# A fused patch-embedding, attention and mixture-of-experts kernel: first attention group overlapped with tokenization, chunk steps reordered

### What does this kernel compute?

```python
# 64 images of 128x128 -> 64 sequences of 64 patches (4096 tokens), 128 channels, float32
x = _unfold_patches(inputs)
g = _noisy_linear(x, W1_w, ...)                 # 256 -> 128
x = g * tanh(softplus(g)) * _noisy_linear(x, W2_w, ...)
h = _pos_encoding(x @ W3_w.T + W3_b)

def attention(x):                               # x = _layernorm(h)
    qkv = (x @ W_qkv).reshape(b, t, HD, 2, H)   # 8 heads of 16; q is also k
    score = -(qsq[..., :, None] + qsq[..., None, :] - 2.0 * dots)
    a = jnp.sqrt(jnp.sum(q * q, axis=(2, 3), keepdims=True))
    x_norm = jnp.sqrt(jnp.sum(x * x, axis=-1))
    bmax = jnp.max(x_norm, axis=1)              # per sequence
    attn = softmax(100.0 * score / (a * bmax + 1e-10))
    return concat_heads(attn @ v) @ W_proj + b_proj
h = h + attention(_layernorm(h))

def ffn(x):                                     # 32 experts, top 2, x = _layernorm(h)
    sel_val, sel_idx = top_k(sigmoid(xt @ expert_sel.T), 2)
    hid = relu(einsum('td,edh->teh', xt, keys))
    return einsum('teh,te,ehv->tv', hid, w, values)
out = h + ffn(_layernorm(h))
```

### What was edited?

The attention's small buffers no longer lie over the gate's buffer; the expert stage's buffers do. With that, the transpose, q/v projection and norms of attention group 0 stand among the last three tokenization steps, in banks of their own. The first layer norm's last step (`ln1_apply`) of groups 3 to 7, and the statistics of groups 5 to 7, move into the attention loop. The norm maxima are taken in three pieces (8, 12 and 12 tiles) and not two. In the chunk loop the steps of one round are transpose n+1, first matmul n, second matmul n-1; before, they were first matmul n, transpose n+1, second matmul n.

```diff
+    NORMS = ((0, 8, 1, 0), (8, 12, 7, 0), (20, 12, 0, P))   # first tile, tiles, bank, column
...
-            for n in range(GROUPS + 1):
-                if n < GROUPS:
-                    gate_in(n)
-                if n >= 1:
-                    gate_log(n - 1)
-                if n < GROUPS:
-                    gate_exp(n)
-                if n >= 1:
-                    gate_recip(n - 1)
-                if n < GROUPS:
-                    gate_square(n)
-                if n >= 3:
-                    ln1_apply(n - 3)
...
-            act.wait_ge(S["m_u"], GROUPS - 1)
-            e_xT(0)
-            ln1_apply(GROUPS - 2)
-            for q in range(2):
-                e_sq(0, q)
-            for q in range(2):
-                e_q(0, q)
-                e_v(0, q)
+            for n in range(GROUPS - 1):
+                gate_in(n)
+                if n >= 1:
+                    gate_log(n - 1)
+                gate_exp(n)
+                if n >= 1:
+                    gate_recip(n - 1)
+                gate_square(n)
+                if 3 <= n <= 5:
+                    ln1_apply(n - 3)
+                if n == 5:
+                    e_xT(0)
+            e_sq(0, 0)
+            e_sq(0, 1)
+            e_q(0, 0)
+            e_q(0, 1)
+            gate_in(GROUPS - 1)
+            e_v(0, 0)
+            gate_log(GROUPS - 2)
+            e_v(0, 1)
+            gate_exp(GROUPS - 1)
+            gate_recip(GROUPS - 2)
             e_a(0)
-            ln1_apply(GROUPS - 1)
+            gate_square(GROUPS - 1)
             e_aT(0, 0)
             e_aT(0, 1)
+            gate_log(GROUPS - 1)
             e_bT(0)
+            gate_recip(GROUPS - 1)
             for g in range(GROUPS - 1):
                 nxt, old = True, g >= 1
                 if old:
@@ -556,6 +574,8 @@
                     e_sel(g - 1)
                 if nxt:
...
                 if nxt:
                     e_bT(g + 1)
+                if g + 3 < GROUPS:
+                    ln1_apply(g + 3)
...
             for n in range(5, CHUNKS):
-                f_h(n)
                 if n + 1 < CHUNKS:
                     f_xT(n + 1)
-                f_y(n)
-                store_chunk(n)
+                f_h(n)
+                f_y(n - 1)
+                store_chunk(n - 1)
+            f_y(CHUNKS - 1)
+            store_chunk(CHUNKS - 1)
 
...
                     dve.tensor_copy(keyc[:, n % KR, t:t + 1, :], keys_sb[:, bass.ds(e, 1), :]).then_inc(S["keys_copied"], 1)
 
+            for n in range(GROUPS - 1):
+                gate_min(n)
+                if n >= 1:
+                    gate_inner(n - 1)
+                if n >= 2:
+                    ln1_add(n - 2)
+                if n >= 3:
+                    ln1_shift(n - 3)
+                if n >= 1:
+                    gate_out(n - 1)
+                if n >= 2:
+                    ln1_stats(n - 2)
+                if n == 4:
+                    seq_norms(0)
+                if n == 5:
+                    seq_norms_out(0)
+            gate_inner(GROUPS - 2)
             d_v(0)
+            gate_min(GROUPS - 1)
+            ln1_add(GROUPS - 3)
             d_cx(0)
-            ln1_shift(GROUPS - 1)
+            gate_inner(GROUPS - 1)
             d_cc(0)
+            gate_out(GROUPS - 2)
             d_bT(0)
+            seq_norms(1)
+            gate_out(GROUPS - 1)
+            ln1_add(GROUPS - 2)
+            seq_norms_out(1)
+            ln1_shift(4)
             for g in range(GROUPS - 1):
                 nxt, old = True, g >= 1
...
                     d_v(g + 1)
+                if g == 0:
+                    ln1_add(GROUPS - 1)
+                if 1 <= g <= 3:
+                    ln1_shift(g + 4)
...
+                if g == 3:
+                    seq_norms_out(2)
+                if g == 1:
+                    ln1_stats(GROUPS - 1)
                 if nxt:
                     d_bT(g + 1)
+                if g == 0:
+                    ln1_stats(GROUPS - 3)
+                    ln1_stats(GROUPS - 2)
                 if old:
...
+                if n == GROUPS - 1:
+                    pe.wait_ge(S["bm_dve"], 2)
...
             def t_s(g, p):
 
+                if g == 0:
+                    pe.wait_ge(S["m_gi"], GROUPS - 1 + p)
+                    if p == 0:
+                        pe.wait_ge(S["m_gate"], GROUPS)
+                    else:
+                        pe.wait_ge(S["h_done"], GROUPS - 1)
...
-            for n in range(GROUPS + 2):
-                if n < GROUPS:
-                    linear(n)
+            for n in range(GROUPS - 1):
+                linear(n)
                 if n >= 2:
                     embed(n - 2)
-                if n == GROUPS // 2 + 2:
+                if n == 4:
                     t_n2(0)
-                if n == GROUPS // 2 + 3:
+                if n == 5:
                     t_bm(0)
-                if n == GROUPS:
                     t_x(0)
-
-            pe.wait_ge(S["m_gate"], GROUPS - 1)
-            pe.wait_ge(S["bm_dve"], 1)
-            t_qv(0)
+                if n == 6:
+                    t_qv(0)
+            linear(GROUPS - 1)
+            embed(GROUPS - 3)
             t_a2(0)
             t_at(0, 0)
             t_at(0, 1)
+            t_n2(1)
             t_bt(0, 0)
             t_bt(0, 1)
+            embed(GROUPS - 2)
             for g in range(GROUPS - 1):
                 nxt, old = True, g >= 1
                 if old:
@@ -1256,6 +1317,8 @@
                     t_count(LAST.index(g - 2))
                     t_before(LAST.index(g - 2))
                 t_s(g, 0)
...
             for n in range(5, CHUNKS):
-                f_m1(n)
                 if n + 1 < CHUNKS:
                     f_tp(n + 1)
-                f_m2(n)
+                f_m1(n)
+                f_m2(n - 1)
+            f_m2(CHUNKS - 1)
 
```

More of the change, by code:

```diff
@@ L51, in vit_tower_kernel @@
     EPS = 1e-5
+    NORMS = ((0, 8, 1, 0), (8, 12, 7, 0), (20, 12, 0, P))
+    NORM_GROUPS = tuple(first // GT for first, _, _, _ in NORMS)
     V_BANK = (6,) * (BLOCKS - 2) + (2, 3)
@@ L54, in vit_tower_kernel, with qv_bank @@
     ROW_BANK, HID_BANK, Y_BANK = 0, 4, 2
+    def qv_bank(g, q):
+        return (1, 0 if g == 0 else 2)[q]
     def x2_at(g):
@@ L124, in vit_tower_kernel @@
         bmaxsq = sb("bmaxsq", [P, TILES])
-        seqmax = sb("seqmax", [TILES // 2, 3, 2])
-        seqmax_b = sb("seqmax_b", [TILES // 2, P])
+        seqmax = sb("seqmax", [12, 3, 2])
+        seqmax_b = sb("seqmax_b", [12, P])
         XS = 2 * T
@@ L144, in vit_tower_kernel @@
         assert o + 2 * GTOK <= XS
[L146 to L150, removed]
+        keyc = arena_b[:, 0:KR * GTOK].rearrange("p (u t d) -> p u t d", u=KR, t=GT)
+        o = KR * GTOK
+        hexT = arena_b[:, o:o + 2 * GTOK].rearrange("p (u t) -> p u t", u=2)
+        o += 2 * GTOK
+        yb = arena_b[:, o:o + 2 * GTOK].rearrange("p (u t d) -> p u t d", u=2, t=GT)
+        o += 2 * GTOK
+        assert o == 2 * 4 * GTOK
         def part(n):
@@ L174, in vit_tower_kernel @@
         rstd = sb("rstd", [P, 2, GT])
+        veps2 = sb("veps2", [P, 2, GT])
+        rstd2 = sb("rstd2", [P, 2, GT])
         all_mv = sb("all_mv", [P, TILES, 2])
@@ L296, in ln1_rstd @@
                 pool.wait_ge(S["ln_eps"], n + 1)
+                if n >= 2:
+                    pool.wait_ge(S["ln_xn"], GT * (n - 1))
                 pool.tensor_tensor(rstd[:, n % 2], veps[:, n % 2], mhalf[:, :], ALU.pow).then_inc(S["ln_rstd"], 1)
@@ L319, in _ @@
             pool.wait_ge(S["s_bg"], 5)
-            for n in range(GROUPS):
+            for n in range(5):
                 ln1_rstd(n)
-                if n >= 1:
+                if 1 <= n <= 3:
                     add_bproj(n - 1)
-            add_bproj(GROUPS - 1)
+            for n in range(5, GROUPS):
+                ln1_rstd(n)
+                add_bproj(n - 2)
+            add_bproj(GROUPS - 2)
             def scatter(b, t, k):
@@ L347, in _ @@
                             scatter(b, t, k)
+                if b == 0:
+                    add_bproj(GROUPS - 1)
             for t in range(TILES):
@@ L422, in e_xT, with qv_half @@
                 act.activation(xnT[:, g % 2], banks[0][:, :], ACT.Copy).then_inc(S["xT_copied"], 1)
-            def qv_half(q):
-                return banks[1 + q][:, :].rearrange("p (t a h d) -> p t a h d", t=2, a=2, h=HEADS)
+            def qv_half(g, q):
+                return banks[qv_bank(g, q)][:, :].rearrange("p (t a h d) -> p t a h d", t=2, a=2, h=HEADS)
             def e_sq(g, q):
@@ L593, in _ @@
             f_xT(0)
+            f_xT(1)
             f_h(0)
@@ L596, in _ @@
             e_rstd2(G - 1)
-            f_xT(1)
+            f_xT(2)
+            f_h(1)
+            e_rstd2(G)
             f_y(0)
             store_chunk(0)
-            e_rstd2(G)
-            f_h(1)
-            f_xT(2)
             e_x2(G - 1)
+            e_x2(G)
+            e_sel(G - 1)
+            f_xT(3)
+            f_h(2)
             f_y(1)
```

(106 more changed lines are left out.)

39 lines of the change are left out of this document (11 added, 28 removed).

### What does the profiler show before the change?

One profiled execution on the slowest core, in us unless ns is written; L12 is line 12 of the kernel. 1 busy time (PEld: TensorE's weight loads), 2 busy tenths in 40 slices (PEclk: granted clock), 3 DMA queues, 4 the chain that ended last, 5 costly groups with the idle time before them and its releaser, 6 DMA issues.

```text
span 333.0 us, 8936 instructions
## 1 busy us (share of the span) xinstructions
PE 254.9 (77%) x3167; PEld 211.7 (64%) x3167; DVE 177.3 (53%) x765; ACT 178.5 (54%) x379; POOL 150.8 (45%) x165
## 2 busy tenths in 40 slices
PE   1799975697999979999897978888887887871000
PEld 0345544586889868898887867877776777761000
DVE  4248898424768769888676862123344315520320
ACT  2278995755668746686615545555545555550000
POOL 5603445300000006776037777757774067763770
PEclk9999997678999999999999999999999999996555
DMA  6999997000000001111714666877898688663231
GB/s 158 383 397 406 397 368 291 1 4 2 2 2 3 5 2 35 57 51 60 208 38 140 204 185 204 247 224 214 216 257 227 195 234 217 175 157 105 54 80 39
DMA packets 60905, 51.97 MB, mean 156 GB/s; under 512 B 4672, under 2 KB 51392, under 8 KB 60608
## 3 DMA queue, kind: packets, MB, share of 16 engines
q1 hardware_dynamic: 35648, 32.53, 29.8%
q10 hardware_dynamic: 21120, 10.49, 10.5%
q0 software_dynamic: 4096, 8.40, 9.4%
HBM read 24.14 MB, written 27.26 MB: 154 GB/s over the span
## 4 chain that ended last, share of the span: by engine, by line
PE 56%; ACT 15%; DVE 7%; issue 7%; POOL 6%; ACTq 4%; DMA 3%; POOLq 0%; DVEq 0%
PE bank L1326 13%; PE bank L1023 8%; ACT yb L580 6%; ACT hexT L573 6%; PE bank L1113 6%; PE bank L1153 5%; PE bank L1127 5%; PE bank L1062 4%; POOL arena_a L335 4%; ACTq L587 4%; DMA y_rows<-yb 2%; PE bank L1089 2%; PE bank L1168 2%; PE bank L1079 2%; PE bank L1034 1%
## 5 line engine op out<-in xcount | busy, mean ns | idle before, releaser
L329 POOL DMA_INDIRECT xg_rows<-xn,pos_u x64 | 62.4, 975 | 96.7 <-DVE pos_u L919 77.8
L335 POOL DMA_INDIRECT arena_a<-y_rows,pos_u x64 | 60.8, 949 | 40.8 <-issue 37.5
L1326 PE MATMUL bank<-values_sb,hexT 128*128 x320 | 46.2, 287 | 20.7 <-ACT hexT L573 20.7
L1326 PEld LDWEIGHTS bank<-values_sb,hexT 128*128 128x128 f32 x320 | 38.8, 191 | 29.5 <-issue 29.2
L938 DVE COPY keyc<-keys_sb 128x128 f32 x160 | 27.2, 244 | 48.0 <-PE bank L1307 43.6
L1307 PE MATMUL bank<-arena_a,keyc 128*128 128x128 f32 x320 | 42.7, 276 | 1.3 <-issue 1.3
L580 ACT ACTIVATE yb<-bank 128x512 f32<-128x512 f32 x40 | 23.9, 597 | 33.1 <-PE bank L1326 31.6
L1307 PEld LDWEIGHTS bank<-arena_a,keyc 128*128 128x128 f32 x320 | 38.9, 192 | 1.8 <-issue 1.8
L573 ACT ACTIVATE hexT<-bank 128x512 f32<-128x512 f32 x40 | 23.9, 597 | 28.3 <-PE bank L1307 27.7
L1023 PE MATMUL bank<-arena_a,wn_t 128*128 128x512 f32 x64 | 31.4, 643 | 2.3 <-DVE wn_t L662 2.3
L981 DVE SCALAR_TENSOR_TENSOR h<-arena_a,topw,h 128x128 f32<-128x128 f32 x32 | 11.2, 350 | 40.3 <-DMA arena_a<-y_rows,pos_u 40.3
(11 more groups left out here) (139 smaller groups left out, 436.5 us busy)
## 6 DMA issues: line engine op xcount, KB each, us to landing
xg_rows<-zeros SPq DMA_DIRECT2D x40, 256.0 KB, 2.8
arena_a<-xg_rows SPq DMA_DIRECT2D x40, 256.0 KB, 3.6
y_rows<-yb ACTq DMA_DIRECT2D x40, 256.0 KB
arena_a<-patches_t SPq DMA_DIRECT2D x8, 512.0 KB, 9.6
keys_sb<-keys_t SPq DMA_DIRECT2D x1, 2048.0 KB, 12.9
values_sb<-values_t SPq DMA_DIRECT2D x1, 2048.0 KB, 17.2
tokens_out<-arena_a SPq DMA_DIRECT2D x8, 256.0 KB, 2.9
xg_rows<-xn,pos_u POOLq DMA_INDIRECT x64, 2.2
```

Of the source, the lines that this page charges most:

```text
L329: pool.indirect_dma_start(xg_dram[b], bass.IndirectOffsetOnAxis(ap=pos_u[:, k, t:t + 1], axis=0), xn[:, t, :], None).then_inc(S[f"scat{b}" ...
L335: pool.indirect_dma_start(yg[:, t % YR, k, :], None, y_dram[block_of(t)], bass.IndirectOffsetOnAxis(ap=pos_u[:, k, t:t + 1], axis=0))\
L1326: mm = pe.matmul(banks[Y_BANK][:, P * t:P * t + P], hexT[:, n % 2, P * t:P * t + P], values_sb[:, bass.ds(e, 1), :].rearrange("p a d -> p ...
```

### What were the times without the change?

| | before |
|---|---|
| median of 3 runs | 334.32 us |
| the profiled execution, its time / its span | 334.71 / 333.0 us |
| TensorE busy | 254.9 us (77%) |
| VectorE / ScalarE / GpSimd busy | 177.3 / 178.5 / 150.8 us |
| mean granted TensorE clock | 0.929 |
| DMA moved | 51.97 MB |

### What did the forecast say?

The prediction saw reachable idle time in the chunk stage, with rounds then set by TensorE's 2.48 us and DMA near saturation, and at the head. 334.3 - 12.5 - 10 + 3 = 314.8 us, given as 314, range 305 to 323.

### Faster or slower?

Faster: a run takes 5.5% less time than it did.

The changed kernel takes 315.61 us (median of 4 runs, 312.14 to 321.34) against 333.26 us for the kernel before beside it. The ratio is 0.9451, with a 95% interval from 0.9326 to 0.9577. Runs of one kernel differ by several microseconds, with the granted TensorE clock (0.945 in the run of 312.14 us, 0.934 in that of 314.67 us), so stages are compared within profiles and whole kernels by their medians and ratios.

The account below looks back on a forecast made before the run.

Parts of the forecast that it names:

- The sum: Whole kernel: 334.3 us less 12.5 in the chunk stage and 10 before first scores, plus 3 in attention, gives 314.8 us.
- The chunk round: Chunk stage, some 34 rounds: the mean round falls from 3.02 to 2.65 us, a gain of 12.5 us.
- TensorE's own work: Chunk stage: without its 0.54 us wait for the hidden copy, TensorE's 2.48 us sets each round.
- DMA near saturation: Chunk stage: DMA needs about 2.35 us a round, its share rises to some 0.95, and stores into two buffers delay rounds.
- The head: Last gate step to first scores, 16.2 us before: first scores come near 56 us, a gain of 10 us.
- The cost in the attention: Attention: moved normalizations cost 2 us and embeddings now standing in group 0 cost 1 us.
- The wait that was foreseen: Attention: extra normalization steps on ScalarE stand before copies the next output projection needs, 2 us of loss.
- What carries a gain to the end: End of the kernel: no term of its own; the chunk stage's 12.5 us is subtracted in full from the kernel time.

### Why was the prediction right in its time, and where its steps were off?

**The main cause.** The kernel went from 333.3 to 315.6 us by two separate gains. The larger is the order of the chunk stage: with it alone the kernel took 323.9 us beside 332.5 us (ratio 0.9657; a first measurement of four runs gave 326.2 beside 333.1), since TensorE's second matmul no longer waits for an eviction that could only begin in the same round; in the whole change the mean round fell from 3.06 to 2.66 us. The smaller is the head: with it alone the kernel took 327.6 us beside 333.1 us (ratio 0.9879, interval 0.9768 to 0.999). The product of the two ratios, 0.954, lies in the interval of the whole (0.9326 to 0.9577).

**The sum: right, and too cautious by the traces.** Forecast were 12.5 us from the chunk rounds and 10 from the head, less 3 in the attention, together 19.5 us, from 334.3 to 314.8 us (given as 314, though 315 is nearer). The medians are 17.7 us apart. The two profiled executions are 22.8 us apart: 13.6 and 11.15 us gained, 1.8 lost up to chunk 5 and 0.1 behind. So by the traces both gains were taken too small and the loss too large, and the forecast came within 2 us of the median in part because the changed kernel's other runs were 2.5 to 9.2 us slower than the profiled one.

**The chunk round: right in its number, in part by luck.** Forecast was a mean round of 2.65 us and 12.5 us gained; the profiles show 2.66 us and 13.6 us. Two errors cancelled. TensorE's own work was taken as 2.48 us, the old round without its wait. It is 2.23 us: with nothing to wait for, the second matmul gives way to the next step after 0.90 us and not 0.99, and the transposes after 0.44 and not 0.60. And the loss on top of it was forecast as 0.17 us a round, by DMA near saturation that holds up the stores from two buffers; it was 0.43 us. About half of it was the number of those buffers: with four and not two, ScalarE's 14.4 us of waits for stores went to none, and the mean round, without the rounds stalled by a combine, went from 2.56 to 2.39 us. One stall of 3.1 us was a combine that waited for its gather, with the next chunk's key copy behind it. With four buffers and the second block's combines later the mean round was 2.38 us, and at a DMA share of 1.00, from 200 to 220 us, TensorE did not wait at all; so the DMA carries rounds well under 2.65 us. What costs the last 0.15 us a round stays open. The Trainium skill ("DMA: Bandwidth & Descriptors", Anatomy of one DMA — SWDGE (gpsimd) path) gives a DMA that GpSimd issues a fixed cost of some 2 us, most of it the wait for the write's receipt. The stores here are issued by ScalarE, and no run here splits their time; the rows show evictions that waited up to 2.1 us on a store issued two rounds earlier.

**The head: right.** Forecast was first scores near 56 us, 10 us earlier; they came at 54.8 us, 11.15 us earlier. The forecast gives the gain to overlap alone, and that it is overlap in the main is estimated, not shown: the steps that ran faster after the change add up to 2.6 us of the 11.15, which is the estimate of the clock's part. Surplus matmuls that held the clock at 1.00 through the old head did not bring the first scores forward (66.2 us), but they also stood in the way of needed steps.

**The cost in the attention: too small within it, near the mark at chunk 5.** The forecast took 2 us for normalizations and 1 us for embeddings moved behind the first scores. From the first group's scores to the last group's, at a granted clock of 1.00 in both, it is 5.1 us: 97.3 us in the changed kernel against 92.2 us in the old kernel with only the chunk order changed. Up to the second matmul of chunk 5 it is 1.8 us (131.8 against 130.0), as the old attention with the new chunk order then lost 1.2 us in front of a routing matmul and ran at a granted clock of 0.70 for 4 us. The embedding is there with 1.05 us. The wait that was foreseen, the output projection behind `ln1_apply` on ScalarE, is there: 1.6 us in three waits. What was missed is VectorE. The first place is in front of the first routing, where TensorE waited 2.8 us for the mask (1.8 us with the old attention). A third norm reduction now stands on VectorE's list before it, and the mask itself took 1.17 us. The timeline of the changed kernel, GpSimd and VectorE:

```profile
108.19 1.43 POOL L313 TENSOR_TENSOR h<-h,bias_b 128x512 f32<-128x512 f32 x1 [11.83 <-ACT xn L409]
...
108.53 1.17 DVE L890 TENSOR_TENSOR mask<-hot 128x128 bf16<-128x128 bf16 x1
```

and the same instruction with the old attention:

```profile
116.78 0.23 DVE L887 TENSOR_TENSOR mask<-hot 128x128 bf16<-128x128 bf16 x1
```

GpSimd's bias addition, moved with the normalizations, ran from 108.19 to 109.62 us, and the mask ended at 109.70. The second place is the new wait of 1.4 us for the second layer norm. Four of its instructions took 2.74 us beside the same addition:

```profile
144.50 2.74 DVE L866 TENSOR_SCALAR xn<-h,mv,rstd 128x128 f32<-128x128 f32 x4
145.35 1.27 POOL L313 TENSOR_TENSOR h<-h,bias_b 128x512 f32<-128x512 f32 x1
```

With the new head and the old chunk order the addition started at 145.43 us and that norm step at 147.47, with nothing beside it:

```profile
147.47 1.11 DVE L866 TENSOR_SCALAR xn<-h,mv,rstd 128x128 f32<-128x128 f32 x4
```

There the step took 1.11 us, and TensorE's wait of 1.4 us was not in the trace. The addition stood beside a step over 128x4 elements instead, which took 1.60 us there and 0.17 us elsewhere. So in the changed kernel some 2.6 us of VectorE's time (0.94 at the mask, 1.63 at the norm) go with this addition, by an estimate from these rows. The Trainium skill ("GPSIMD Engine Reference", Specifications) says that the two engines share their SBUF interfaces and contend when VectorE reads two SBUF inputs, as the mask does; the rows agree. No run was made to move the addition away, so this part is read from traces and not shown by an experiment of its own.

**What carries a gain to the end: not seen.** The forecast passed the chunk stage's gain on to the end one for one. In this change that held: the time from the last second matmul to the end stayed at 33.2 and 33.3 us. But the end is set by GpSimd's last 40 gathers, at 1.25 us each. They begin once the chunks of the second block are stored, and started 16.6 us earlier; the rest of the gain came out of GpSimd's gap before the third block's gathers, which went from 6.63 to 0.49 us and is used up. With four store buffers and later combines the last second matmul came 9.3 us earlier than with four buffers alone, and the time fell by 3.8 us (314.1 to 310.3), as 40 gathers at 1.25 us ran without a gap from 249.8 us to the end.

### What carries over to other kernels?

Where a stage is a loop over engines that pass one item back and forth, give each step of a round another item, so that every wait is for something of the round before; then count the buffers of whatever leaves by DMA, as a shorter round makes two too few. A step moved off one critical place is paid where it lands: look at what stands behind it in program order on its engine, and at what its engine disturbs. Before shortening a stage, find the chain on another engine that starts in the middle of it and runs to the end. What is saved ahead of that start (here the store of the second block's last chunk) is passed on; what is saved behind it is passed on only up to the idle time of that chain, here 6.6 us.

### What did the runs show of the hardware?

- A bf16 addition of 128x128 on VectorE took 0.23 us alone and 1.17 us beside a GpSimd addition of 128x512. In the head of the changed kernel a minimum over 128x512 took 1.53 us beside the same GpSimd line, and 0.42 us without it. VectorE's instruction ended 0.1 us after GpSimd's in the first case and 0.3 us in the second.
- GpSimd issues a gather of 128 rows each 1.25 us, 0.94 us busy and 0.30 us between, at a DMA share of 0.77 (251 to 282 us of the changed kernel) as at 0.30 (282 to 300 us).
- Keeping TensorE busy with surplus matmuls held its granted clock at 1.00 from 53 to 66 us, where it had fallen to 0.50; later, from 120 to 165 us, it was 0.93 in that kernel and 1.00 in the kernel before. Whether one led to the other was not tried.
